# Scores and maxima of a two-layer cross-attention kernel in row groups of 64

### What is the reference?

```python
x = x + tanh(g_xattn[0]) * L0_xattn(layernorm(x), ctx, mask0, Wq, Wk, Wv, Wo, bo)
x = x + tanh(g_ffn[0])   * L0_ffn(layernorm(x), gate_w, gate_up_w, down_w)
x = x + tanh(g_xattn[1]) * L1_xattn(layernorm(x), ctx, ctx, wq, bq, wk, bk, wv, bv, wo, bo, mask1)
x = x + tanh(g_ffn[1])   * L1_ffn(layernorm(x), w_freq_real, w_freq_imag, bias)

# attention: q [B,16,256,16], k and v [B,16,77,16]
scores = einsum('bhqd,bhkd->bhqk', q, k)
scores = where(mask == 0, -1e9, scores)
attn = softmax(scores / 4, axis=-1)
out = einsum('bhqk,bhkd->bhqd', attn, v)
```

### What was edited?

Four of the five chunks of each half are moved so that each lies in the heads of one row group of 64 partitions (chunks 0 and 1 in the lower, 2 and 3 in the upper); the fifth, `REST`, takes the remaining rows in the middle with all 128 partitions. The two rest chunks form the first group. For the others, two key products of 64 partitions, one in each row group and each into its own bank, are issued one after the other; the mask's product now comes first. The maxima are treated likewise, two sets of four heads at a time, with four banks in turn. The number of instructions stays. The second score call before the output projection now holds groups 1 and 2, the one after the turned rows groups 3 and 4, and no score call is left behind the queries. The weight remainders of groups 3 and 4 come before the maxima on VectorE, and the products of the maxima and of the values are interleaved anew on TensorE.

```diff
--- before.py
+++ after.py
@@ -45,9 +45,11 @@
 GP = 2 * H // 4
 ROWS = HC * S2
 ROUTE = 5
-CHUNKS = (0, P, 2 * P, 3 * P, ROWS - P)
+REST = 4
+CHUNKS = (0, P, ROWS - 2 * P, ROWS - P, (ROWS - P) // 2)
 NCH = len(CHUNKS)
 GS = KC * NCH // 2
+GROUPS = (((0, REST), (1, REST)), ((0, 0), (0, 1)), ((0, 2), (0, 3)), ((1, 0), (1, 1)), ((1, 2), (1, 3)))
 NW = 8
 PASSES = ((0, 0), (0, 1), (1, 0))
 POOL_LOW = ()
...
@@ -160,9 +162,10 @@
         def sem(name):
             return ctx.enter_context(nc.semaphore(name))
 
-        bank = [ctx.enter_context(nc.psum_tensor(f"bank{i}", [P, 512], F32)) for i in range(8)]
+        banks = [ctx.enter_context(nc.psum_tensor(f"bank{i}", [P, 2, 512], F32)) for i in range(4)]
+        bank = [banks[i // 2][:, i % 2] for i in range(8)]
         b_t, b_proj, b_small = bank[0], bank[1], bank[2]
-        b_s, b_top, b_pv = bank[3:5], bank[5], bank[6:8]
+        b_top, b_pv = bank[5], bank[6:8]
         b_f = bank[3:6]
 
 
@@ -414,9 +417,11 @@
 
             return wat[:, k].rearrange("p i c n -> p (i c n)").bitcast(F32).rearrange("p (c n) -> p c n", c=KC)
 
-        def a_place(g):
-
-            return b_top[:, 0:4 * S2] if g % 2 == 0 else b_small[:, 0:4 * S2]
+        def a_place(b, g):
+
+            if isinstance(b.i, int) and b.i == 0:
+                return bank[(5, 2)[g % 2]][:, 0:4 * S2]
+            return bank[(5, 2, 3, 4)[g % 4]][:, 0:4 * S2]
 
         def pad(eng, first, end):
 
@@ -440,6 +445,18 @@
             b0 = 2 * int(name[1])
             return (src[0:S2].rearrange("p (b h d) -> p b h d", b=2, h=H),
                     vall[:, b0:b0 + 2, 0], vall[:, b0:b0 + 2, 1])
+
+        def score_place(g, j):
+
+            if g == 0:
+                return bank[3][:, j * S:(j + 1) * S]
+            return banks[(0, 2, 3, 1, 2)[g]][:, j, 0:S]
+
+        def score_group(g):
+
+            if g == 0:
+                return bank[3].rearrange("p (j n) -> p j n", j=2)
+            return banks[(0, 2, 3, 1, 2)[g]][:, :, 0:S]
 
         def low_done(b, g):
 
@@ -773,8 +790,10 @@
                 if not (isinstance(b.n, int) and b.n < 1):
                     act.wait_ge(s.weighted_values, b.n * GS + (g + 1 - GS))
                 slot = (b.par + g) % 2
-                act.activation(pr32[:, slot], b_s[slot][:], ACT.Exp, scale=ROOT)
-                act.activation(pr[:, g, 0], b_s[slot][:], ACT.Exp, scale=ROOT).then_inc(s.weights, 1)
+                act.activation(pr32[:, slot].rearrange("p (j n) -> p j n", j=2), score_group(g),
+                               ACT.Exp, scale=ROOT)
+                act.activation(pr[:, g, 0].rearrange("p (j n) -> p j n", j=2), score_group(g),
+                               ACT.Exp, scale=ROOT).then_inc(s.weights, 1)
 
             def bulk_high(layer, n):
 
@@ -812,10 +831,11 @@
                     a_hi(pv)
                 expo(b, 0)
                 expo(b, 1)
+                expo(b, 2)
                 if front:
                     h_hi(nx)
-                expo(b, 2)
                 expo(b, 3)
+                expo(b, 4)
                 if front:
                     q_hi(nx)
                 if tail:
@@ -824,7 +844,6 @@
                     v_spread(nx, 0)
                 if tail:
                     tail_out(pv)
-                expo(b, 4)
                 if pre:
                     h_norm(b.after(2))
                 if front:
@@ -1049,7 +1068,7 @@
                 dve.wait_ge(s.top_scores, b.n * GP + g + 1)
                 t, q = g // 4, g % 4
                 dve.tensor_reduce(bm[:, t, MROW + 4 * q:MROW + 4 * q + 4],
-                                  a_place(g).rearrange("p (h k) -> p h k", h=4),
+                                  a_place(b, g).rearrange("p (h k) -> p h k", h=4),
                                   AX, ALU.max).then_inc(s.maxima, 1)
 
             def normalise(b):
@@ -1161,21 +1180,19 @@
                     renorm(pv)
                 if pre:
                     pre_stats(b.after(2))
+                w_low(b, 3)
+                w_low(b, 4)
                 if front:
                     q_low(nx)
                     maxima(nx, 0)
                     maxima(nx, 1)
                     maxima(nx, 2)
                     maxima(nx, 3)
-                w_low(b, 3)
-                if front:
-                    maxima(nx, 4)
                 if pre:
                     pre_norm(b.after(2))
                 if front:
+                    maxima(nx, 4)
                     maxima(nx, 5)
-                w_low(b, 4)
-                if front:
                     maxima(nx, 6)
                     maxima(nx, 7)
                 if tail:
@@ -1447,7 +1464,7 @@
             def top_scores(b, g):
 
                 t, q = g // 4, g % 4
-                dst = a_place(g)
+                dst = a_place(b, g)
                 if g == 0:
                     pe.wait_ge(s.queries_high, b.n + 1)
                     pe.wait_ge(s_kbd[b.par], 16 * HC * (b.half + 1))
@@ -1460,6 +1477,24 @@
                 pe.matmul(dst, identb[:], bm[:, t, 0:S2].unsqueeze(1).to_broadcast([P, 4, S2]),
                           start=False, stop=True).then_inc(s.top_scores, 1)
 
+            def top_pair(b, k):
+
+                t, c = k // KC, k % KC
+                if k == 0:
+                    pe.wait_ge(s.queries_high, b.n + 1)
+                    pe.wait_ge(s_kbd[b.par], 16 * HC * (b.half + 1))
+                    pe.wait_ge(s.mask_ready, b.n)
+                elif k > 1:
+                    pe.wait_ge(s.maxima, b.n * GP + 2 * (k - 1))
+                for u in range(2):
+                    pe.matmul(a_place(b, 2 * k + u), identb[:],
+                              bm[:, t, 0:S2].unsqueeze(1).to_broadcast([P, 4, S2]), start=True, stop=False)
+                for u in range(2):
+                    rows64 = slice(u * 64, (u + 1) * 64)
+                    last = pe.matmul(a_place(b, 2 * k + u), qT[rows64, b.par, 0, c, t * P:(t + 1) * P],
+                                     kbd[rows64, b.par, 0, c, 4 * u:4 * u + 4], start=False, stop=True)
+                    last.then_inc(s.top_scores, 1)
+
             def t_mask(b):
                 pe.wait_ge(s.maxima, GP * (b.n + 1))
                 for t in range(QT):
@@ -1467,33 +1502,51 @@
                                         bm[:, t], identb[:])
                 last.then_inc(s.mask_turned, 1)
 
-            def scores(b, g):
-
-                def keys(j):
-                    c, start = (2 * g + j) // NCH, CHUNKS[(2 * g + j) % NCH]
+            def score_keys(b, ki, c, chunk):
+
+                flat = kbd[:, b.par, ki, c].rearrange("p h k -> p (h k)")[:, CHUNKS[chunk]:CHUNKS[chunk] + P]
+                return flat if chunk == REST else flat[chunk // 2 * 64:chunk // 2 * 64 + 64]
+
+            def masked(g, j, start):
+
+                c, chunk = GROUPS[g][j]
+                first = c * ROWS + CHUNKS[chunk]
+                keys = mhead[:].rearrange("p h k -> p (h k)")[:, first:first + P]
+                return pe.matmul(score_place(g, j), keys, mrhs[:], start=start, stop=not start)
+
+            def scores_rest(b):
+
+                pe.wait_ge(s.queries_low, b.n + 1)
+                pe.wait_ge(s_kbd[b.par], 16 * HC * (b.half + 1))
+                for j in range(2):
+                    c = GROUPS[0][j][0]
                     for n, (ki, qi) in enumerate(PASSES):
-                        pe.matmul(b_s[(b.par + g) % 2][:, j * S:(j + 1) * S],
-                                  kbd[:, b.par, ki, c].rearrange("p h k -> p (h k)")[:, start:start + P],
-                                  qT[:, b.par, qi, c], start=n == 0, stop=False)
-
-                def masked(j):
-                    c, start = (2 * g + j) // NCH, CHUNKS[(2 * g + j) % NCH]
-                    return pe.matmul(b_s[(b.par + g) % 2][:, j * S:(j + 1) * S],
-                                     mhead[:].rearrange("p h k -> p (h k)")[
-                                         :, c * ROWS + start:c * ROWS + start + P],
-                                     mrhs[:], start=False, stop=True)
-
-                if g == 0:
-                    pe.wait_ge(s.queries_low, b.n + 1)
-                    pe.wait_ge(s_kbd[b.par], 16 * HC * (b.half + 1))
-                if g >= 2:
-                    pe.wait_ge(s.weights, b.n * GS + (g - 1))
+                        pe.matmul(score_place(0, j), score_keys(b, ki, c, REST), qT[:, b.par, qi, c],
+                                  start=n == 0, stop=False)
+                    if j == 0:
+                        pe.wait_ge(s.mask_ready, b.n + 1)
+                    last = masked(0, j, False)
+                last.then_inc(s.scores, 1)
+
+            def scores(b, c):
+
+                g = 1 + 2 * c
+                if c == 0:
+                    if isinstance(b.i, int) and b.i == 0:
+                        pe.wait_ge(s.bulk_low, NU * (b.layer + 1))
+                else:
+                    pe.wait_ge(s.weights, b.n * GS + 2)
                 for j in range(2):
-                    keys(j)
```

(66 more changed lines are left out.)

### What does the profiler show before the change?

How to read it: one execution, slowest core, us unless ns; L and a number is a source line. 1 busy time by engine, 2 the same in 40 slices (tenths; PEclk the granted TensorE clock), 3 DMA queues, 4 the chain that set the end, 5 groups by cost and what they waited for, 6 DMA issues and landing times.

```text
span 1262.7 us, 34202 instructions
## 1 busy us (share of the span) xinstructions
PE 1186.1 (94%) x11636; PEld 994.0 (79%) x11636; DVE 890.4 (71%) x2612; ACT 570.7 (45%) x1165; POOL 265.4 (21%) x374
## 2 busy tenths in 40 slices
PE   4899999997899999999999999999998999999996
PEld 3688888885688887888887888888886778878774
DVE  4688888896665765766756667675556788878773
ACT  4576666664322423324224242422224666665653
POOL 5034444444300000000000000000003344334410
PEclk9999999998999999999999999999999999999998
DMA  9444444455431220211301313111103232222310
GB/s 290 166 139 154 151 147 147 151 164 186 167 108 33 80 88 28 96 60 42 125 33 62 97 64 95 34 34 34 48 28 90 67 93 80 85 80 84 92 39 17
DMA packets 81590, 119.32 MB, mean 95 GB/s; under 512 B 27229, under 2 KB 49645, under 8 KB 79468
## 3 DMA queue, kind: packets, MB, share of 16 engines
q1 hardware_dynamic: 63740, 60.97, 15.8%
q0 software_dynamic: 12592, 48.00, 11.7%
q10 hardware_dynamic: 5184, 9.44, 1.9%
HBM read 64.46 MB, written 47.19 MB: 88 GB/s over the span
## 4 chain that ended last, share of the span: by engine, by line
PE 80%; DVE 9%; issue 4%; ACT 2%; SPq 2%; DMA 1%; POOL 0%; ACTq 0%; DVEq 0%; POOLq 0%
PE bank L1714 30%; PE bank L1727 15%; PE bank L1541 7%; PE bank L1475 5%; PE bank L1397 5%; PE bank L1417 3%; PE bank L1528 3%; PE bank L1458 3%; PE bank L1460 2%; PE bank L1481 2%; PE bank L1539 1%; PE bank L1552 1%; PE bank L1443 1%; DVE att L1064 1%; PE bank L1501 1%
## 5 line engine op out<-in xcount | busy, mean ns | idle before, releaser
L1714 PE MATMUL bank<-tiles,we 128*128 128x256 f16 x3456 | 413.1, 273 | 9.8 <-issue 8.8
L1714 PEld LDWEIGHTS bank<-tiles,we 128*128 128x128 f16 x3456 | 335.1, 98 | 58.4 <-issue 19.6
L915 ACT ACTIVATE tiles<-bank 128x256 f32<-128x256 f32 x288 | 110.5, 384 | 360.4 <-PE bank L1714 348.8
L1327 DVE SCALAR_TENSOR_TENSOR tiles<-bank,tiles 128x256 f32<-128x256 f32 x288 | 122.0, 424 | 180.7 <-ACT tiles L915 179.2
L1727 PE MATMUL bank<-we,tiles 128*128 128x256 f16 x1728 | 231.1, 273 | 6.7 <-DVE tiles L1331 5.8
L1727 PEld LDWEIGHTS bank<-we,tiles 128*128 128x128 f16 x1728 | 162.7, 98 | 39.8 <-DVE tiles L1331 17.3
L1475 PE MATMUL bank<-qT,kbd 128*128 128x256 f16 x960 | 150.2, 274 | 2.8 <-issue 1.9
L1051 DVE TENSOR_REDUCE bm<-bank 128x4 bf16<-128x308 f32 x256 | 116.8, 474 | 23.0 <-PE bank L1460 14.8
L1333 DVE TENSOR_TENSOR tiles<-tiles 128x256 f16<-128x256 f32 x288 | 122.6, 426 | 9.8
L456 DVE TENSOR_TENSOR pr<-pr 128x512 f16<-128x512 f32 x160 | 108.2, 682 | 18.0 <-ACT pr L777 15.2
L1475 PEld LDWEIGHTS bank<-qT,kbd 128*128 128x128 f16 x960 | 92.1, 98 | 20.0 <-issue 3.0
(11 more groups left out here) (189 smaller groups left out, 1645.9 us busy)
## 6 DMA issues: line engine op xcount, KB each, us to landing
expert_out<-zeros SPq DMA_DIRECT2D x16, 896.0 KB
tiles<-expert_in SPq DMA_DIRECT2D x37, 256.0 KB, 2.7
wes<-in_guT POOLq DMA_DIRECT2D x9, 1024.0 KB, 5.3
expert_out<-tiles ACTq DMA_DIRECT2D x36, 256.0 KB, 2.0
pr<-in_guT POOLq DMA_DIRECT2D x7, 1024.0 KB, 5.2
yg<-in_dnT POOLq DMA_DIRECT2D x7, 1024.0 KB, 6.8
xin<-in_x SPq DMA_DIRECT2D x16, 256.0 KB
xb<-in_x SPq DMA_DIRECT2D x16, 256.0 KB, 2.8
```

The lines of the kernel that those rows point to most:

```text
L915: act.activation(ge[:, fc % 2], bank[1 + fc % 3][:, 0:S], ACT.Gelu, scale=INV).then_inc(s.gelu, 1)
L1327: dve.scalar_tensor_tensor(a32[:, fc % 2], bank[1 + fc % 3][:, S:2 * S], INV, ge[:, fc % 2], ALU.mult, ALU.mult).then_inc(s.product, 1)
L1714: last = pe.matmul(bank[1 + fc % 3][:, half * S:(half + 1) * S], gate_up[:, par, c, i, col:col + P], xT[:, j, c], start=n == 0, stop=n == 5)
```

### How long did it take before?

| | before |
|---|---|
| median of 3 runs (lowest to highest) | 1263.32 us (1262.62 to 1268.33) |
| profiled execution: its own time, its span | 1264.22 us, 1262.7 us |
| TensorE busy over the span | 1186.1 us, 94% |
| VectorE, ScalarE busy over the span | 890.4 us (71%), 570.7 us (45%) |
| attention of layer 0, 150 to 200 us of the span | TensorE 48.72 us, VectorE 44.14, ScalarE 32.51, clock 1.00 |
| attention of layer 1, 1150 to 1200 us of the span | TensorE 48.79 us, VectorE 39.95, ScalarE 30.72, clock 1.00 |
| one reduction to maxima (L1051), one weight remainder (L456) | 474 ns, 682 ns |
| chain that ended last | TensorE 80%, VectorE 9%, issue 4% |

### Did it help?

New time over old: 1.0172, so slower.

The changed kernel takes 1286.46 us (median of 8 runs, 1284.97 to 1289.81) against 1264.99 us before (8 runs, 1262.62 to 1268.33): 1.0172 times as long, 95% interval 1.0155 to 1.0190. It is slower by 21.5 us. The profiled execution took 1285.24 us.

What follows compares the result with a forecast made beforehand. The prediction took a loop through TensorE and VectorE as the bound: nothing in layer 0, 3 to 9 us over 15 batches of layer 1, taken as 5 us, giving 1268 us, range 1246 to 1286.

Steps and rivals of the forecast that it cites:

- The loop through VectorE, not TensorE's load, sets the end: Both attention stages: a loop through TensorE and nearly full VectorE binds, so 58 us less TensorE time does not count alone.
- The residual starts 0.2 us later: Ahead of the output projection: the second score call holds 10 slots instead of 8, delaying the residual by 0.2 us.
- TensorE gets 1.8 us less per batch: Scores and maxima on TensorE: 12 x 0.11 + 4 x 0.13 = 1.8 us less per batch, 58 us over 32 batches.
- In layer 0 nothing moves: Layer 0 batches: VectorE's 0.22 us wait for the last value products repays the later residual, so no time changes.
- The wait in layer 1: VectorE before the last two maxima: the wait stays, near 0.9 us against 0.78, with the Fourier product ahead of them.
- The total for a batch of layer 1: Layer 1: last maxima's wait and earlier weight remainders cost 0.2 to 0.6 us more per batch, taken as 5 us overall.
- the 1285 us that was named for row groups that do not run side by side: Ahead of the projection: without side-by-side row groups, ten slots would be sixteen and the time would pass 1285 us.
- The strongest way to the other side: Both layers: shorter TensorE work empties half of VectorE's waits, giving 1249 us; chance of faster by over 0.5%: 0.30.

### Why the prediction had the side right and the size wrong

The kernel went from 1264.99 to 1286.46 us; 1268 us was predicted, with a range up to 1286 us. The main cause of the loss is the longer score call ahead of the output projection. It takes 1.29 us where 0.88 us stood before, and it lies on the loop that carries one batch to the next: from the turned attention rows to the next residual a batch takes 4.00 us in layer 1 where it took 3.60 us, and 4.00 us in layer 0 where it took 3.68 us. Over 15 batches of each layer that is an estimated 11 us of the 21.5 us. The second cause is the row groups in the products for the maxima, 0.22 us a batch in layer 1 and 0.14 us in layer 0, an estimated 5 us. The third, argued and not isolated, is a granted clock that falls in four batches of layer 0, about 5 us.

- **The loop through VectorE, not TensorE's load, sets the end.** The prediction said so, from VectorE's few waits and TensorE's missing ones. It holds: TensorE's work shrank (busy for 45.27 us between 1150 and 1200 us, 48.79 us before) and each batch got longer. From the maxima the loop goes to the normalising, the turned rows, the score call, the projection, the residual, and back to the queries and the maxima. The reading of VectorE's waits was incomplete: in the same batch of layer 1 it also waited 0.89 us for the reciprocal deviations from GpSimd and 0.41 us for a DMA. The 0.89 us are the same after the change.

- **"The residual starts 0.2 us later" was half the size, and is the largest term.** Ten slots of 0.11 us, the time of one full product, were counted for the call, 1.1 us; the call takes 1.29 us where 0.88 us stood before, 0.4 us more. That this counts in the loop is shown from both sides. With the scores' products over all 128 rows, the call nearly 0.5 us longer, a batch of layer 1 took 18.32 instead of 17.87 us and one of layer 0 17.18 instead of 16.75 us. With two of three passes left out of this call in layer 1, a batch there took 17.49 us, and its stretch from the turned rows to the residual 3.64 us, nearly as before the change.

- **"TensorE gets 1.8 us less per batch" was too large.** It took two key products of 64 rows, one in each row group, as one slot of 0.11 us, the time of one full product, and the maxima's likewise as 0.13 us. Twelve of the scores' products take 0.76 us, and the four mask products ahead of them 0.53 us, so a call takes 1.29 us and a pair of calls saves 0.9 us over full rows, not 1.3 us. In the maxima the row groups save nothing: one pair takes 0.59 us, four full products 0.53 us. Masks over 128 rows and keys over 64 alternate there, and each change of the kind costs about 0.1 us (0.36 us for two masks that otherwise take 0.26 us, and 0.23 us for two keys that together should take 0.13 us). With full rows in the maxima alone the kernel took 1276.39 us, 10.1 us less than with row groups, and the stretch from the residual to the turned rows was no longer than before the change (13.67 us in layer 1, 13.69 us before). The Trainium skill, "TensorEngine Tiling (Array Packing)", Key Properties, says that a change of the tiling mode drains TensorE; these 0.1 us agree with it.

- **"In layer 0 nothing moves" was wrong**: layer 0 lost 12.1 us. VectorE's wait of 0.26 us ahead of the residual grew to 0.73 us, and the wait of 0.22 us that was to pay for the later projection, ahead of the normalising, did not pay: a new one of 0.74 us for the last maxima opened in front of it. So a batch takes 16.75 instead of 16.28 us, 0.32 us of it behind the turned rows and 0.14 us ahead of them. And TensorE's granted clock went from 1.00 to 0.50, that is to 1.2 GHz, in four batches, which took 17.4 to 18.2 us; before, it held 1.00 through the steady part of the stage. The prediction had no term for the clock.

- **The wait in layer 1 was predicted near 0.9 us and measured at 1.89 us.** The last two maxima begin only 0.6 us later after the residual than before (11.33 against 10.74 us); the rest of the wait is VectorE coming earlier, since the weight remainders no longer stand between the maxima. The place of the last pair behind the Fourier product was seen, but its time was taken from full-speed pairs. Each of the four pairs is slower, and the first of its two results comes only after both masks: with full rows the kernel went to 17.63 us a batch, and with each product behind its own mask to 17.49 us. TensorE also stood still for 0.79 us ahead of the first pair until the queries' high part had come, which ScalarE now makes behind the last exponentials; what that costs no run shows.

- **The total for a batch of layer 1 came out within its range in part by luck.** It is 0.59 us, and 0.2 to 0.6 us were forecast, from the remainders and the last maxima. But 0.40 us of it lie behind the turned rows and only 0.22 us on the side of the maxima. Over the whole layer it was 10.1 us, and 5 us had been taken. The time also passed the 1285 us that was named for row groups that do not run side by side. They did run side by side in the scores: with full rows there the kernel took 1296.30 us.

- **The last pair's place is worth more than the change lost by it.** With the last pair of the maxima's products alone moved ahead of the logits and the Fourier product, the wait was gone and the kernel took 1270.62 us, 15.8 us less. But the kernel before had its last products behind the Fourier product too, so this is in part a delay that it had as well: from the residual to the turned rows a batch of layer 1 now took 13.16 us, and 13.69 us before the change. How much the kernel before would gain by the same move was not run.

- **The strongest way to the other side, that emptier TensorE would halve VectorE's waits, did not happen with this order.** With the last pair early and the maxima over full rows a batch of layer 1 took 17.00 us, 0.28 us below the kernel before, and the whole 1263.61 us, a ratio of 0.9981 (0.9961 to 1.0001), which is not clear of no change. The gain there lies wholly ahead of the turned rows; the stretch with the longer score call was still 3.98 us.

What stays open is what decides in which batch of layer 0 the clock falls. It fell in the wait of 0.56 us ahead of the turned mask in the change, but only in four of the batches that have this wait, and near one of 0.26 us with the last pair early. With the scores over full rows there were the same waits of up to 0.56 us, with the maxima over full rows waits of 0.53 us, and with the maxima over full rows and the last pair early waits of up to 0.76 us, and it did not fall in the steady part in any of the three. The cost of the falls in the change is about 5 us (18.0 to 18.2 less 16.9 us in three batches, and an estimated 1.2 us in the fourth, of 17.4 us), which is worked out from the distances and not shown by a run that changes the clock alone.

### What carries over to other kernels?

When TensorE and another engine are both nearly full, walk the loop that carries one batch to the next and price each term on it; the work saved beside the loop brought nothing here, and a call on it that grew by 0.4 us cost that in every batch. Compare the stretches of the loop before and after, and not the waits alone: a wait also grows when the work ahead of it is moved away. An edit that wins back most of a loss has not shown the loss's cause if it would have helped the kernel before as well. Put the products that a chain of reductions waits for ahead of long products that nobody on the loop needs yet. Row groups of 64 pay where many such products follow one another, as twelve did here, and lose where two of them stand between products over all rows.

### What did the runs show of the hardware that was not expected?

- Two products of 64 rows in different row groups and banks run side by side: 12 of them with 256 columns took 0.76 us, 0.063 us each, and full ones 0.11 us each. Going over to row groups and back costs about 0.1 us each way: two mask products ahead of them took 0.36 instead of 0.26 us.
- The granted clock fell inside the steady part of layer 0, each time to 0.50 for about 3 us, in the profiled executions of the three kernels that have the row groups in the scores and in the maxima: four times in the change, four with the last pair early, and also where passes were left out in layer 1. It did not fall there in the kernel before, nor in any of the four with full rows in one of the two. So a term for the clock belongs into the sum when a nearly full TensorE gets a new order of products; what decides the moment of a fall these runs do not show.
- The reductions to maxima did not become faster (472 ns, 474 ns before). Two in a row take 0.86 us when both banks are ready, in layer 0 before the change too, and took 1.04 us in layer 1 before it, where the products for the second were issued after the first had started.
